# Chunks 1 to 3 scaled by ScalarE, the products along w between the two convolution halves, and one more reload slot

## The edit

- ScalarE scales chunks 1 to 3; GpSimd begins with chunk 4. GpSimd's clearing of `x2` moves ahead of its first chunk.
- The casts of one row per chunk that wrap around the 16-row buffer (14 of 32x512) go from VectorE to ScalarE.
- TensorE's `along_w1` stands between the halves of the convolution instead of behind them.
- The ratios of the earlier groups are computed before `largest(QT - 1)` and cover all groups but the last 6; the last 6 go with the quartered ones.
- Constants and small tables lie side by side in one buffer, which takes a reloaded chunk once they are used up; 9 chunks instead of 8 are reloaded before slots are used again.

```diff
-    PL = XS + 8
+    PL = XS + 9
...
+        spare = sb("spare", [128, NL + 256 + 384 + 192 + 160 + NT])
...
+            if k == XS + 7:
+                return spare[:, 0:FC]
...
+        FILL = 4
...
                 if n == XS + 7:
+                    sp.wait_ge(mixed_transposed, 2)
+                if n == XS + 8:
                     sp.wait_ge(h_inverse_done, 8)
...
             pool.wait_ge(quantise_tables_ready, 1)
-            pool.wait_ge(scaled, 1)
-            for t in range(1, T):
+            nc.gpsimd.memset(x2[:], 0.0).then_inc(spectrum_cleared, 1)
+            pool.wait_ge(spectrum_cleared, 1)
+            pool.wait_ge(scaled, FILL)
+            for t in range(FILL, T):
                 pool.wait_ge(chunk_landed[t % XS], (t // XS + 1) * 16)
...
+                if (t - 2) % 4 == 3:
+                    pool.wait_ge(wrapped_rows, (t - 2) // 4 * 2 + 1)
+                if (t - 2) % 4 == 0 and t > 2:
+                    pool.wait_ge(wrapped_rows, (t - 2) // 2)
...
+            def wrapped(t):
+                rounded, inner = scaled_buf[:, t % 2].rearrange("p (g w) -> p g w", g=4), slice(2, 2 + HW)
+                act.wait_ge(scaled, t + 1)
+                if t % 4:
+                    act.wait_ge(conv_half_done, 2 * t - 5)
+                    act.activation(q_upper[96:128, 0, inner], rounded[96:128, 3], ACT.Copy).then_inc(wrapped_rows, 1)
+                else:
+                    act.wait_ge(own_rows_done, t)
+                    act.activation(q_lower[0:32, 15, inner], rounded[0:32, 0], ACT.Copy).then_inc(wrapped_rows, 1)
...
+            for t in range(1, FILL):
+                act.wait_ge(scaled, t)
+                act.wait_ge(chunk_landed[t], 16)
+                if t >= 2:
+                    act.wait_ge(quantised_done, t - 1)
+                act.activation(scaled_buf[:, t % 2], xslot(t), ACT.Identity, bias=qtab[:, 2:3],
+                               scale=qtab[:, 1:2]).then_inc(scaled, 1)
...
+                if 3 <= i < T - 1 and i % 4 in (0, 3):
+                    wrapped(i)
...
+                if n == QT - 1:
+                    earlier_ratios()
                 largest(n)
-            earlier_ratios()
...
                     nc.vector.tensor_copy(q_upper[96:128, 13:16, inner], rounded[96:128, 0:3])
-                    nc.vector.tensor_copy(q_upper[96:128, 0, inner], rounded[96:128, 3])
...
-                    if t:
-                        nc.vector.tensor_copy(q_lower[0:32, 15, inner], rounded[0:32, 0])
...
             def conv(t, h):
                 pe.wait_ge(quantised_done, t + 1 + h)
+                if t and t % 4 == 0 and h == 0:
+                    pe.wait_ge(wrapped_rows, t // 2 - 1)
+                if t % 4 == 3 and h == 1 and t < T - 1:
+                    pe.wait_ge(wrapped_rows, (t + 1) // 2)
...
                     conv(i - 2, 0)
+                if 5 <= i and i - 5 < T:
+                    along_w1(i - 5)
...
                     conv(i - 2, 1)
-                if 5 <= i and i - 5 < T:
-                    along_w1(i - 5)
```

More of the change, by code:

```diff
@@ L69, in build @@
         rows_buf = sb("rows_buf", [128, 2 * FC])
-        ymix = sb("ymix", [128, 4 * 4 * KM])
         sign_s = sb("sign_s", [128, 1])
-        first_s = sb("first_s", list(first.shape))
+        NL = later.shape[1]
+        spare = sb("spare", [128, NL + 256 + 384 + 192 + 160 + NT])
+        later_s, ymix = spare[:, 0:NL], spare[:, NL:NL + 256]
+        weights_raw, weights_q = spare[:, NL + 256:NL + 640], spare[:, NL + 640:NL + 832].bitcast(BF16)
+        first_s, partial_sums = spare[:, NL + 832:NL + 992], spare[:, NL + 992:NL + 992 + NT]
         negm_s, mean_s = first_s[:, 0:C], first_s[:, C:C + 128]
-        later_s = sb("later_s", list(later.shape))
         own_group_s, eh_s, ew_s = later_s[:, 0:NG], later_s[:, NG:NG + 256], later_s[:, NG + 256:NG + 384]
         id_s, comb_s, gsum_s, gbc_s, pavg_s = (later_s[:, NG + 384 + 128 * k:NG + 512 + 128 * k] for k in range(5))
-        partial_sums = sb("partial_sums", [128, NT])
         ones_s = sb("ones_s", [128, 128])
@@ L82, in build @@
         QT = NT - LAST
[L83 to L86, removed]
+        LATE = 6
+        LT = NT - LATE
+        last_squares = x2[:, 4 * NT:4 * NT + 4 * LATE]
+        last_largest = x2[:, 4 * NT + 4 * LATE:4 * NT + 8 * LATE]
+        last_tables = x2[:, 4 * NT + 8 * LATE:4 * NT + 11 * LATE]
+        variances = x2[:, 0:LT]
         square_sums = sb("square_sums", [128, T])
-        weights_raw = sb("weights_raw", [128, 2 * 3 * 2 * C])
-        weights_q = sb("weights_q", [128, 2 * 3 * 2 * C], BF16)
         bias_column = sb("bias_column", [128, 1])
@@ L98, in build @@
         own_tables = sb("own_tables", [128, 2 * NG])
-        ratios = sb("ratios", [128, LAST + 1])
+        ratios = sb("ratios", [128, LATE + 1])
         ps = [ctx.enter_context(nc.psum_tensor(f"ps{k}", [128, 2048], F32)) for k in range(2)]
@@ L178, in place @@
                 return xslot((KEPT + k) % XS)
-            k = (r_size + 2 * FC, r_size, r_size + FC, 0, FC, 2 * FC, 3 * FC, tail)[k - XS]
+            if k == XS + 7:
+                return spare[:, 0:FC]
+            k = (r_size + 2 * FC, r_size, r_size + FC, 0, FC, 2 * FC, 3 * FC, None, tail)[k - XS]
             return area[:, k:k + FC]
@@ L212, in build @@
         own_rows_done = sem("own_rows_done")
+        wrapped_rows = sem("wrapped_rows")
         quantised_done = sem("quantised_done")
@@ L357, in _ @@
             pool.wait_ge(quantise_tables_ready, 1)
-            pool.wait_ge(scaled, 1)
-            for t in range(1, T):
+            nc.gpsimd.memset(x2[:], 0.0).then_inc(spectrum_cleared, 1)
+            pool.wait_ge(spectrum_cleared, 1)
+            pool.wait_ge(scaled, FILL)
+            for t in range(FILL, T):
                 pool.wait_ge(chunk_landed[t % XS], (t // XS + 1) * 16)
[L361 to L364, removed]
+                pool.wait_ge(quantised_done, t - 1)
+                pool.wait_ge(conv_half_done, 2 * t - 7)
+                if (t - 2) % 4 == 3:
+                    pool.wait_ge(wrapped_rows, (t - 2) // 4 * 2 + 1)
+                if (t - 2) % 4 == 0 and t > 2:
+                    pool.wait_ge(wrapped_rows, (t - 2) // 2)
                 nc.gpsimd.tensor_scalar(scaled_buf[:, t % 2], xslot(t % XS), qtab[:, 0:1],
                                         qtab[:, 1:2], ALU.add, ALU.mult).then_inc(scaled, 1)
-                if t == 4:
-                    nc.gpsimd.memset(x2[:], 0.0).then_inc(spectrum_cleared, 1)
         NWL = (12 + 4 + 2) * 16
@@ L396, in squares @@
                     for h in range(4):
-                        k = 4 * (n - QT) + h
+                        k = 4 * (n - LT) + h
                         act.activation(gslot(n % NGS)[:, quarter(h)], gslot(n % NGS)[:, quarter(h)], ACT.Square,
@@ L401, in squares @@
                 act.activation(gslot(n % NGS), gslot(n % NGS), ACT.Square, bias=st(1, n),
-                               accum_out=st(2, n)).then_inc(squares_done, 1)
+                               accum_out=last_squares[:, 4 * (n - LT):4 * (n - LT) + 1] if n >= LT else
+                               st(2, n)).then_inc(squares_done, 1)
             act.wait_ge(ones_written, 1)
@@ L518, in link @@
                 dve.wait_ge(vector_step_done, chain[0])
+            link(nc.vector.memset(x2[:, 4 * NT:4 * NT + 8 * LATE], 0.0))
             nc.vector.memset(ones_s[:], 1.0).then_inc(ones_written, 1)
@@ L525, in largest @@
                 dve.wait_ge(squares_done, n + 1)
-                nc.vector.tensor_reduce(st(3, n), gslot(n % NGS), AXX, ALU.max).then_inc(largest_square_done, 1)
+                most = last_largest[:, 4 * (n - LT):4 * (n - LT) + 1] if n >= LT else st(3, n)
+                nc.vector.tensor_reduce(most, gslot(n % NGS), AXX, ALU.max).then_inc(largest_square_done, 1)
             def weights():
@@ L572, in earlier_ratios @@
                 dve.wait_ge(earlier_squares_spread, 1)
-                link(nc.vector.tensor_scalar(variances, bank(7)[:, 0:QT], 1.0 / N, EPS, ALU.mult, ALU.add))
+                link(nc.vector.tensor_scalar(variances, bank(7)[:, 0:LT], 1.0 / N, EPS, ALU.mult, ALU.add))
                 link(nc.vector.reciprocal(variances, variances))
-                link(nc.vector.tensor_tensor(variances, variances, stat[:, 3 * NT:3 * NT + QT], ALU.mult))
+                link(nc.vector.tensor_tensor(variances, variances, stat[:, 3 * NT:3 * NT + LT], ALU.mult))
                 link(nc.vector.tensor_reduce(col(14), variances, AXX, ALU.max))
-                link(nc.vector.tensor_scalar(ratios[:, LAST:LAST + 1], col(14), 1.0e-29, None, ALU.max))
+                link(nc.vector.tensor_scalar(ratios[:, LATE:LATE + 1], col(14), 1.0e-29, None, ALU.max))
             for n in range(QT):
@@ L586, in _ @@
                     own_rate()
+                if n == QT - 1:
+                    earlier_ratios()
                 largest(n)
-            earlier_ratios()
             for n in range(QT, NT):
```

(18 more changed lines are left out.)

## What the kernel has to compute

```python
# x: (8, 32, 512, 512) f32
def _gn(v, G=16, eps=1e-5): ...     # group norm: per image, 2 channels a group
# layer 0: int8 quantised 3x3 convolution of gn(x); scale = max |gn(x)| over ALL images
s = jnp.max(jnp.abs(t)); q = jnp.clip(jnp.round(t * (127 / s)), -127, 127)
x = x + conv3x3(q_x, q_w) * (s_x * s_w / 127**2) + bias
# layer 1: spectral convolution of gn(x)
xf = rfft2(gn(x), norm='ortho')     # 2 x 16 rows of modes, 16 columns kept
y = einsum('ijab,ejab->eiab', R, xf[:, :, ix, :16])
x = x + irfft2(out_f)
```

## Where the time went without the edit

| what | value |
|---|---|
| time, median of 2 runs | 1186.45 us (1185.45 to 1187.44) |
| profiled execution | 1186.7 us; span of its slowest core 1184.9 us |
| busy: PE, DVE, ACT, POOL | 63%, 71%, 62%, 7% |
| last transfer of the first pass landed | 784 us |
| first scaling of own chunks | 822.5 us |
| DMA, whole span | 379.71 MB, mean 320 GB/s |
| loads `ring<-in_xo` | 32 of 1024 KB |
| reloads `x_scratch` | 10 into ring, 8 into area, 1024 KB each |

### One profiled run, no edit

One profiled execution on the slowest core, in us unless ns is written; L12 is line 12 of the kernel. 1 busy time (PEld: TensorE's weight loads), 2 busy tenths in 40 slices (PEclk: granted clock), 3 DMA queues, 4 the chain that ended last, 5 costly groups with the idle time before them and its releaser, 6 DMA issues.

```text
span 1184.9 us, 14249 instructions; the slowest of 8 cores (1172.8 to 1184.9 us)
## 1 busy us (share of the span) xinstructions
PE 748.3 (63%) x6058; PEld 279.4 (24%) x6058; DVE 838.0 (71%) x501; ACT 738.8 (62%) x817; POOL 77.4 (7%) x55
## 2 busy tenths in 40 slices
PE   3565666656666565666566566664799999766600
PEld 0111111111111111111111111111456666631100
DVE  1767687676676767677776777679999997369810
ACT  3777777777777777777777777785477777300000
POOL 3000000000000000000000000001444340000000
PEclk9667566666656666566665666665899999987655
DMA  9999999999999999999999999999799951789999
GB/s 293 337 340 342 341 340 345 337 338 343 340 338 343 339 333 344 339 340 343 342 344 337 344 340 341 343 316 340 255 329 324 320 191 62 249 266 331 339 359 330
DMA packets 35487, 379.71 MB, mean 320 GB/s; under 512 B 4256, under 2 KB 4576, under 8 KB 6496
## 3 DMA queue, kind: packets, MB, share of 16 engines
q1 hardware_dynamic: 30240, 345.09, 86.3%
q10 hardware_dynamic: 4608, 33.56, 7.9%
q0 software_dynamic: 576, 0.15, 0.1%
HBM read 326.35 MB, written 52.43 MB: 320 GB/s over the span
## 4 chain that ended last, share of the span: by engine, by line
DMA 55%; PE 19%; DVE 13%; ACT 7%; issue 1%; SPq 0%; DVEq 0%
DMA ring<-in_x 50%; PE ps L860 6%; ACT ring L401 5%; DVE x L526 5%; PE ps L811 4%; DMA out<-ring 3%; PE ps L880 3%; PE ps L896 2%; DVE ring L786 2%; DMA ring<-x_scratch 1%; DVE ring L670 1%; DVE x L593 1%; ACT ps L387 1%; DVE area L653 1%; PE ps L833 1%
## 5 line engine op out<-in xcount | busy, mean ns | idle before, releaser
L526 DVE TENSOR_REDUCE x<-ring 128x1 f32<-128x4096 f32 x98 | 432.9, 4420 | 188.2 <-ACT ring L401 188.2
L811 PE MATMUL ps<-ring,first_s 128*32 128x512 f32 x1600 | 339.4, 990 | 162.9 <-DMA ring<-in_x 162.9
L401 ACT ACTIVATE ring<-ring,x 128x4096 f32<-128x4096 f32 x98 | 363.5, 3709 | 3.2
L387 ACT ACTIVATE ps<-ps 128x512 f32<-128x512 f32 x128 | 74.4, 581 | 138.2 <-PE ps L811 137.5
L526 DVE TENSOR_REDUCE x<-area 128x1 f32<-128x4096 f32 x27 | 119.3, 4420 | 46.9 <-ACT area L401 46.9
L833 PE MATMUL ps<-partial_sums,first_s 128*128 128x1 f32 x256 | 62.5, 313 | 111.6 <-ACT ps L387 111.6
L811 PEld LDWEIGHTS ps<-ring,first_s 128*32 128x32 f32 x1600 | 66.6, 148 | 280.6 <-issue 262.7
L833 PEld LDWEIGHTS ps<-partial_sums,first_s 128*128 128x128 f32 x256 | 51.5, 251 | 320.6 <-ACT ps L387 320.6
L365 POOL TENSOR_SCALAR area<-ring,qtab 128x2048 int16<-128x2048 f32 x31 | 66.3, 2138 | 903.1 <-DVE area L643 812.7
L811 PE MATMUL ps<-area,first_s 128*32 128x512 f32 x448 | 90.7, 951 | 42.9 <-DMA area<-in_x 42.9
L860 PE MATMUL ps<-area,weights_q 128*64 128x512 bf16 x768 | 99.9, 396 | 14.4 <-DVE area L663 7.2
(11 more groups left out here) (158 smaller groups left out, 395.9 us busy)
## 6 DMA issues: line engine op xcount, KB each, us to landing
ring<-in_x SPq DMA_DIRECT2D x98, 2048.0 KB, 42.8
area<-in_x SPq DMA_DIRECT2D x27, 2048.0 KB, 42.8
ring<-in_xo SPq DMA_DIRECT2D x32, 1024.0 KB, 10.9
out<-ring ACTq DMA_DIRECT2D x24, 1024.0 KB, 32.2
x_scratch<-ring SPq DMA_DIRECT2D x18, 1024.0 KB, 12.5
ring<-x_scratch SPq DMA_DIRECT2D x10, 1024.0 KB, 17.6
area<-x_scratch SPq DMA_DIRECT2D x8, 1024.0 KB, 11.0
out<-area ACTq DMA_DIRECT2D x8, 1024.0 KB, 45.6
```

What stands on the lines that cost most here:

```text
L387: act.activation(bank(n % 3), bank(n % 3), ACT.Identity, accum_out=partial_sums[:, n:n + 1]).then_inc(group_partial_sums_done, 1)
L401: act.activation(gslot(n % NGS), gslot(n % NGS), ACT.Square, bias=st(1, n), accum_out=st(2, n)).then_inc(squares_done, 1)
L526: nc.vector.tensor_reduce(st(3, n), gslot(n % NGS), AXX, ALU.max).then_inc(largest_square_done, 1)
L811: last = mm(bank(n % 3)[32 * g:32 * g + 32, :], negm_s, gslot(n % NGS)[:, j * HW:(j + 1) * HW], start=(j < 4), stop=(j >= 4))
```

## Timing with the edit

The edit hardly moved the run time (-0.37%).

| | before | changed |
|---|---|---|
| median, us | 1185.95 (22 runs) | 1181.33 (23 runs) |
| ratio | 1 | 0.9963, 95% interval 0.995 to 0.9975 |
| profiled execution, us | 1186.7 | 1183.01 |
| span of its slowest core, us | 1184.9 | 1181.2 |

The kernel is faster by 0.37%, 4.4 us (3.0 to 5.9 by the interval), where 9.3 us were forecast. The range given, 1172.5 to 1183.5 us, holds the time.

What follows compares the result with a forecast made beforehand. VectorE was taken to bound the convolution's start, TensorE the loop from 870 on, and DMA the end, with the first pass unchanged. The terms 4.8 + 0.5 + 1 + 3.0 = 9.3 us gave 1177.2 us, range 1172.5 to 1183.5.

Steps and rivals of the forecast that it cites:

- moving the products along w: Chunk loop: changes the order, not the amount, of TensorE's work, full from 870 on; no time of its own.
- Scaling by ScalarE: Start of the convolution: three long VectorE casts in the chain each fall from 2.3 to 0.7 us, 4.8 us gained.
- Reordered ratios: Start of the convolution: removes at most 2.1 us; counted as 0.5 us because VectorE is nearly always busy there.
- Wrapped copies off VectorE: Loop, 820 to 870 only: relieving VectorE helps about 0.5 us for each of a few chunks, counted as 1 us.
- One more reload slot: Last stage, bound by DMA: one more preloaded chunk moves 1.05 MB earlier, at 344 GB/s 3.0 us gained.
- VectorE bound the loop up to 870: Loop, 820 to 870: TensorE, busy for 35.97 us, has idle room to follow a faster VectorE; TensorE full from 870.
- The rival: Loop: ScalarE's 14 wrapped copies delay turned chunks and TensorE, 12.6 us lost against 9.3 gained, 1190 us; no separate chance.

## Looking back

### Why the prediction was right in its total range and wrong in the size of the gain

The main cause of the measured outcome: the new order of TensorE's work, products along w between the two halves of the convolution, costs 5.05 us up to the last of these products and takes back about half of what the other parts gain. With the products put back behind both halves, and nothing else different, the kernel took 1176.38 us, 0.9915 of before (0.988 to 0.9949), against 1181.33 and 0.9963 (0.995 to 0.9975). The forecast was 9.3 us faster and the change made the kernel 4.4 us faster; the time lies in the stated range because the range was wide enough for the missing half.

**The step that failed.** The prediction said that moving the products along w "changes the order and not the amount of TensorE's work", and put no time on it. The amount is unchanged, but the order decides which waits are covered. Two things happened.

First, the tail, 2.1 us. The second halves of the last two turned chunks are copied by VectorE, 1.23 us each, and the products need them. In the old order TensorE had turned the whole last chunk before it came to the products of the one before it, so only the last copy was waited for. TensorE at the end of the loop of the kernel before, core 6, with the transposes at L880 and the products at L896:

```profile
1001.32 1.21 PE L880 MATMUL ps<-later_s,ring 64*128 64x64 f32 x32
1002.46 1.08 PE L896 MATMUL ps<-area,later_s 128*32 128x128 f32 x32
1003.47 1.22 PE L880 MATMUL ps<-later_s,ring 64*128 64x64 f32 x32
1004.61 1.08 PE L896 MATMUL ps<-area,later_s 128*32 128x128 f32 x32
1006.10 1.08 PE L896 MATMUL ps<-area,later_s 128*32 128x128 f32 x32 [0.40 <-DVE area L716]
```

And on core 6 of the changed kernel, where the products (L930) stand between the two halves of a chunk's transposes (L914):

```profile
997.88 1.08 PE L930 MATMUL ps<-area,spare 128*32 128x128 f32 x32
998.89 1.21 PE L914 MATMUL ps<-spare,ring 64*128 64x64 f32 x32
1001.02 1.08 PE L930 MATMUL ps<-area,spare 128*32 128x128 f32 x32 [0.92 <-DVE area L746]
1002.03 0.71 PE L914 MATMUL ps<-spare,ring 64*128 64x64 f32 x16
1004.16 1.08 PE L930 MATMUL ps<-area,spare 128*32 128x128 f32 x32 [1.41 <-DVE area L746]
```

Waits of 0.92 and 1.41 us stand where one of 0.40 us stood, 1.9 us more. All eight cores show it: 8.0 us from the last convolution to the last product, where it was 6.9 with one 1.0 us group of products more in it. With the old order for the last three groups alone it is 5.9 us.

Second, the loop, 2.2 to 2.95 us. The period of 5.14 us a chunk is the same in both orders, but TensorE stops more often without waiting for another engine: for 3.2 us a core (median) in the changed kernel, 2.8 and 2.4 in two others with the new order, against 0.8, 0.85, 0.7 and 1.7 in the four kernels with the old one. The longest, on core 2 of the changed kernel (timeline of TensorE):

```profile
893.75 0.58 PE L914 MATMUL ps<-spare,ring 64*128 64x64 f32 x11
898.32 0.34 PE L914 MATMUL ps<-spare,ring 64*128 64x64 f32 x5 [3.98 <-issue]
898.59 1.90 PE L894 MATMUL ps<-area,spare 128*64 128x512 bf16 x12
```

The gap of 3.98 us falls after 11 of 16 transposes, and the program has no wait among these 16. So no other engine's result was missing. What was missing is TensorE's own supply of instructions. The profile's queue named "instruction" with the number q8 moved 0.79 MB in 48 packets on core 6, and in the chunk loop one came every 7.3 us (median of all cores). The DMA queues of core 2, first in 885.4 to 896.0, then in 896.0 to 898.3, around the end of that gap (packets, MB, share):

```profile
q1 hardware_dynamic: 432, 3.16, 95.7%
```

```profile
q1 hardware_dynamic: 105, 0.75, 95.7%
q8 instruction: 1, 0.02, 2.6%
q14 instruction: 1, 0.01, 0.9%
```

For 10.6 us no packet of q8 ran; the next one started 1.8 us after TensorE had stopped and landed at 897.1, and TensorE went on at 898.32. All stalls end alike. In the traces of the changed kernel, the kernel before and the six experiments there are 143 on the 64 cores, and each ends 0.7 to 1.6 us after a packet of q8 has landed; by chance that would hold for about one in eight. A packet of q14, the other instruction queue, landed in the 2 us before the end of only 14 of them. The stalls also stand at fixed places of the program: 125 to 127 matmuls apart or a multiple of that, which is 7.4 us of TensorE's work at 5.14 us a chunk, the distance of the packets. Three other cores of the changed kernel stopped at the very matmul of the 3.98 us.

The Trainium skill, Runtime: NRT & Kernel Launch, section "Instruction fetch mechanics", says that instructions come in 16 KiB blocks by a DMA queue of the sequencer's own and calls the cost mostly hidden. The trace agrees on the packet size (0.79 MB / 48) and on "mostly": about 20 packets a core came in this stretch of the loop, and 3 of them (median) showed as a stall in the changed kernel.

The packets before a stall came late: 8.8 us after the one before (median), where the median of all is 7.3. With the later loads cut to a quarter there were 12 stalls on the eight cores in place of 22, in a single run. Why the new order brings more of them (22 to 30 on eight cores, against 10 to 16 in the old order) is open.

**The steps that held.**

- Scaling by ScalarE, forecast 4.8 us. The first addition came 4.6 us sooner (14.5 to 9.9 us after the tables). Alone, added to the kernel before, it brought 5.3 us (ratio 0.9955), and TensorE followed. The cast took 2.29 us because GpSimd's scaling, 3.07 us from 823.79, held it: the cast began at 825.12 and ended 0.55 us after GpSimd did, where by itself it takes 0.68 us, so nearly all of it was done after GpSimd had finished. The Trainium skill, SBUF — State Buffer, section "Who interferes with whom", says that the two engines share a port pair as an exclusive lock and that the loser waits out the other's whole instruction. The trace agrees for the cast. For GpSimd it is less plain: its scaling, from 823.79, began 0.02 us before VectorE's first cast and still took 3.07 us where it takes 2.05 by itself, while that first cast took 0.69 us, no more than usual.
- Reordered ratios, forecast 0.5 us. On core 6 the last square sum (816.46, then 817.48) to the last table (822.34, then 822.70) fell from 5.88 to 5.22 us: 0.66. The medians of the eight cores fell from 5.8 to 5.2. No run has this part alone, so what reached the time is not shown.
- Wrapped copies off VectorE, forecast 1 us up to 870: with them back on VectorE the loop was 1.0 us longer, and 0.8 us of that was there when the convolution of chunk 8 began, 48.3 us after the tables against 47.5.
- One more reload slot, forecast 3.0 us: the last stage fell from 133.8 to 130.65 us, and to 130.6 with the slot alone. The time with the slot alone fell by 1.7 us (0 to 3.3).

The sum without the order was thus good: with the products put back behind the convolution, the ratio 0.9915 is 10.1 us (6.0 to 14.2), forecast 9.3.

**A reading that was off without harm.** The prediction had VectorE bound the loop up to 870. On core 6 of the kernel before the products along w already followed each other every 5.14 us from 853 to 869, so TensorE was full earlier. The room for a faster VectorE came from the first 22 us, where TensorE was busy for 11.21 us at a mean granted clock of 0.63 of full speed; in the changed kernel it was busy for 13.03 us at 0.80 and got through 126 matmuls in place of 70.

**The rival.** That ScalarE's wrapped copies would hold TensorE up and make the kernel slower did not happen; no gap between matmuls in the loop of the changed kernel was put down to ScalarE.

### What to carry to other kernels

When a group of work moves within an engine's order, price the last rounds of the loop apart from its steady state: there the neighbours that covered a wait are missing. Here the steady period stayed at 5.14 us, and the last two rounds cost 2.1 us. A change made of several parts is worth taking apart even where its sum is a gain, since one part took back half here. And where an engine stops in the middle of a group without a wait, look whether a packet of its instruction queue has just landed.

### What the runs showed of the hardware that was not expected

- TensorE stopped for 0.2 to 4.0 us within runs of matmuls that wait for no other engine, and went on 0.7 to 1.6 us after a packet of its instruction queue had landed. Over the 150 us of the loop looked at this came to 0 to 5.9 us a core in the runs of this study.
- A long stall can cost more than its own length, by the clock. After the 3.98 us the granted clock fell to 0.50, 1.2 GHz, from 899.5 to 903.0: the next 12 matmuls took 1.90 us where they take 1.49, and the next 32 products 1.94 where they take 1.08. On core 1 of the same run the clock fell after a stall of 2.70 us. On core 3, after one of 2.15 us, it stayed at 1.00. Windows of core 2 (length, then busy us and count of PE, PEld, DVE, ACT and POOL, then the clock, DMA share and GB/s):

```profile
894.00:898.00 4.00, 0.34 (x11) 0.20 (x8) 3.97 (x6) 0.00 (x0) 1.08 (x1) 1.00 0.94 320
900.00:902.00 2.00, 2.00 (x36) 1.39 (x32) 1.28 (x1) 1.70 (x2) 1.25 (x1) 0.50 0.99 340
904.00:910.00 6.00, 6.00 (x104) 3.51 (x100) 5.19 (x7) 4.84 (x6) 1.23 (x1) 1.00 0.95 288
```

- Two engines in each other's way lost time on both sides: VectorE's cast 2.3 in place of 0.69 us, and GpSimd's scaling 2.87 to 3.07 in place of 2.05 us.
